# An attention and mixture-of-experts layer on one core: first group of heads projected into stacked rows, another order at the beginning, and the last norm in two pieces

**Profile.** One profiled execution on the slowest core, in us unless ns is written; L12 is line 12 of the kernel. 1 busy time (PEld: TensorE's weight loads), 2 busy tenths in 40 slices (PEclk: granted clock), 3 DMA queues, 4 the chain that ended last, 5 costly groups with the idle time before them and its releaser, 6 DMA issues.

```text
span 276.3 us, 5810 instructions
## 1 busy us (share of the span) xinstructions
PE 234.9 (85%) x1834; PEld 169.5 (61%) x1834; DVE 186.2 (67%) x789; ACT 165.7 (60%) x325; POOL 184.6 (67%) x333
## 2 busy tenths in 40 slices
PE   0661986986999998999989968999959997999983
PEld 0531654664665866667757745767747875777751
DVE  1424859599958897978869698474724678575650
ACT  2420675755777587776785658575457466644651
POOL 3503988678998899978996689433653553566561
PEclk9995799799999999999999999999989999999997
DMA  6917300272000560003746100022321350270011
GB/s 176 356 36 201 90 1 0 57 199 55 0 2 1 127 182 2 2 0 79 179 130 185 51 7 1 2 76 90 112 73 51 103 152 2 105 224 19 2 38 38
DMA packets 16030, 22.15 MB, mean 80 GB/s; under 512 B 2880, under 2 KB 7104, under 8 KB 15872
## 3 DMA queue, kind: packets, MB, share of 16 engines
q1 hardware_dynamic: 16000, 21.78, 27.6%
HBM read 12.20 MB, written 1.18 MB: 48 GB/s over the span
## 4 chain that ended last, share of the span: by engine, by line
PE 61%; DVE 12%; POOL 9%; ACT 9%; issue 4%; DMA 2%; SPq 1%; POOLq 0%; ACTq 0%; DVEq 0%
PE bank L744 61%; DVE sc L584 7%; POOL sc L238 6%; ACT pr L317 2%; POOL act_lo L263 2%; DMA wmod_sb<-in_w_mod 2%; ACT h_t L272 1%; POOL rstd L218 1%; ACT act_hi L430 1%; DMA qk_st<-qk 1%; ACT L447 1%; ACT h_hi L272 1%; SPq L168 1%; DVE mx L584 1%; DVE xn L496 1%
## 5 line engine op out<-in xcount | busy, mean ns | idle before, releaser
L238 POOL TENSOR_SCALAR sc<-sc,mx 128x256 f32<-128x256 f32 x256 | 120.9, 497 | 32.7 <-DVE mx L584 32.7
L584 DVE CUSTOM_DVE_ANT_0 sc<-bank,decay 128x256 f32<-128x256 f32 x256 | 91.5, 419 | 19.2 <-PE bank L744 18.5
L317 ACT ACTIVATE pr<-bank 128x512 f32<-128x512 f32 x128 | 69.5, 595 | 33.2 <-PE bank L744 33.2
L263 POOL TENSOR_TENSOR act_lo<-act,act_hi 128x512 fp32r<-128x512 f32 x36 | 46.4, 1291 | 46.0 <-ACT act_hi L430 46.0
L744 PE MATMUL bank<-id_f,sc 128*128 128x128 f32 x512 | 70.9, 282 | 4.9 <-ACT pr L317 3.3
L744 PEld LDWEIGHTS bank<-id_f,sc 128*128 128x128 f32 x512 | 58.4, 144 | 18.5 <-POOL sc L238 8.3
L709 DVE TENSOR_TENSOR gate_u<-bank,cwb 128x512 f32<-128x512 f32 x32 | 22.0, 688 | 27.4 <-PE bank L744 26.7
L447 ACT ACTIVATE bank<-bank 128x512 f32<-128x512 f32 x32 | 18.6, 582 | 27.5 <-PE bank L744 27.3
L744 PE MATMUL bank<-pr,v_one 128*32 128x256 f32 x512 | 34.6, 388 | 0.0
L744 PE MATMUL bank<-qk_st 32*128 32x256 f32 x256 | 16.8, 337 | 16.7 <-DVE mx L584 11.3
L715 DVE TENSOR_TENSOR act<-gate_u,bank 128x512 f32<-128x512 f32 x36 | 24.7, 687 | 8.7 <-ACT gate_u L451 3.8
(11 more groups left out here) (93 smaller groups left out, 268.0 us busy)
## 6 DMA issues: line engine op xcount, KB each, us to landing
qk_st<-qk SPq DMA_DIRECT2D x64, 128.0 KB, 2.7
cwb<-cw_dram SPq DMA_DIRECT2D x64, 128.0 KB, 2.9
wgu_sb<-in_w_gu SPq DMA_DIRECT2D x1, 1152.0 KB, 7.1
out_dram<-x_all SPq DMA_DIRECT2D x4, 256.0 KB, 2.7
x_all<-in_x SPq DMA_DIRECT2D x1, 768.0 KB, 6.3
wd_sb<-in_w_d SPq DMA_DIRECT2D x1, 576.0 KB, 8.8
wmod_sb<-in_w_mod SPq DMA_DIRECT2D x1, 384.0 KB, 4.2
x_all<-in_x SPq DMA_DIRECT2D x1, 256.0 KB, 2.8
```

What stands on the lines that cost most here:

```text
L238: last = nc.gpsimd.tensor_scalar(sc[:, n % RING, t, :], sc[:, n % RING, t, :], -1.0, mx[:, n % RING, t:t + 1], ALU.mult, ALU.add)
L263: nc.gpsimd.tensor_tensor(act_lo[:, u % FR, :], act[:, u % FR, :], act_hi[:, u % FR, :].bitcast(F32), ALU.subtract).then_inc(s["alo_ok"], 1)
L317: nc.scalar.activation(pr[:, n % RING, :, :].rearrange("p a b -> p (a b)"), ps_t[n % 2][:], ACT.Exp, scale=-1.0).then_inc(s["exp_done"], 1)
L584: last = nc.vector.tensor_tensor_reduce(sc[:, n % RING, t, :], ps_s[n % SB][:, t * SEQ:t * SEQ + SEQ], decay[:, t, :], 1.0, NEG, ALU.mult, ...
```

**Starting point.**

| what | value |
|---|---|
| median of 3 runs | 277.91 us (277.07 to 282.48) |
| the profiled execution, its own time | 278.13 us |
| its span in the profile | 276.3 us |
| PE busy | 234.9 us, 85% of the span |
| DVE, ACT, POOL busy | 186.2, 165.7, 184.6 us (67%, 60%, 67%) |
| chain that ended last | PE 61%, DVE 12%, POOL 9%, ACT 9% |

**Reference program.**

```python
mod = (_silu(c) @ wmod).reshape(8, 6, 1, -1)
sa, ca, ga, sb, cb, gb = (mod[:, i] for i in range(6))      # ga, gb: magnitude at least 0.25
h = _layernorm(x) * (1 + ca) + sa
q, k, v = (h @ W.T + b for each of q, k, v)                 # 16 heads of 8 features
scores = einsum('bqhd,bkhd->bhqk', q, k) * 8 ** -0.5
scores = scores * exp(-alpha * abs(i - j))                  # decay
x = x + ga * (softmax(scores) @ v @ Wo.T + bo)
h = _layernorm(x) * (1 + cb) + sb
shared = silu(h @ Sg) * (h @ Su) @ Sd
probs = softmax(h @ Wr)                                     # 16 experts, the best 2 are kept
routed = sum over e of cw[:, e] * (silu(h @ Wg[e]) * (h @ Wu[e]) @ Wd[e])
x = x + gb * (routed + shared)
```

**Change tried.** Three things are changed together.

The first group of heads of chunk 0 is not stacked by DMA. Its columns of `Wq` and `Wk` are loaded a second time, each repeated four times (`w_first`, 128 KB, `v_first` with biases and masks), so that a projection writes all 128 stacked rows at once. ACT takes the high part in the rows that are to hold a low part (it uses `act_hi` as room), and DVE subtracts it and writes `qk_st`. The other three groups of chunk 0 and all other chunks are stacked by DMA as before.

The beginning is in another order: the modulation weights are loaded and multiplied in two parts (the first two vectors, then the other four); POOL fills `v_one` before the first norm; ACT takes a small exponential right after the first silu; PE computes the first scores before the V projection; DVE writes the low parts of the ordinary projection between the heads of the first quad. On DVE the splits of weights come one quad behind ACT's. In all norms POOL negates the mean before the power.

The last norm on POOL is in two pieces around the eighth unit's `act_lo`, and the steps that use it (ACT, PE, DVE) stand two to four units later. `y_t` shares the room of `res_t`.

```diff
-SPLITS = ((), (), (0,), (1, 2), (3,), (4, 5), (6,), (7, 8))
+SPLITS = ((), (0,), (1,), (2, 3), (4,), (5, 6), (7, 8), ())
...
-        y_t = sb("y_t", [P, CHUNK])
+        y_t = res_t
...
-            for ap, dram in ((ct_sb[:], c_t), (wmod_sb[:], w_mod)):
+            for ap, dram in ((ct_sb[:], c_t), (wmod_sb[:, SA:CA1 + 1, :], w_mod[:, SA:CA1 + 1, :])):
                 sp.dma_start(ap, dram).then_inc(s["ld_mod"], 16)
-            for ap, dram in ((id_f[:], ident), (wa_sb[:], w_attn), (vec_sb[:], vecs)):
+            sp.dma_start(wmod_sb[:, GA_IN:, :], w_mod[:, GA_IN:, :]).then_inc(s["ld_mod_b"], 16)
+            for ap, dram in ((id_f[:], ident), (wf_sb[:], w_first), (vf_sb[:], v_first)):
+                sp.dma_start(ap, dram).then_inc(s["ld_first"], 16)
+            for ap, dram in ((wa_sb[:], w_attn), (vec_sb[:], vecs)):
                 sp.dma_start(ap, dram).then_inc(s["ld_attn"], 16)
...
-                if g == 0 or c == 0:
+                if g == (0 if c else 1):
                     sp.wait_ge(s["qk_lo_ok"], c * 2 + 2)
...
-                    stack(c, g)
+                    if c or g:
+                        stack(c, g)
...
-            def rstd_of(c, mv_, var_, rstd_, ready, mid, done):
+            def rstd_of(c, mv_, var_, rstd_, nmean_, ready, mid, done, neg, shifted):
                 pool.wait_ge(s[ready], c + 1)
                 nc.gpsimd.tensor_scalar(var_[:], mv_[:, :, 1], 1.0, EPS, ALU.mult, ALU.add).then_inc(s[mid], 1)
+                if c:
+                    pool.wait_ge(s[shifted], c)
+                nc.gpsimd.tensor_scalar(nmean_[:], mv_[:, :, 0], -1.0, None, ALU.mult).then_inc(s[neg], 1)
                 pool.wait_ge(s[mid], c + 1)
                 nc.gpsimd.tensor_tensor(rstd_[:], var_[:], nhalf[:], ALU.pow).then_inc(s[done], 1)
...
             pool.wait_ge(s["pool_init"], 1)
-            ln1(0)
             nc.gpsimd.memset(v_one[:], 0.0).then_inc(s["pool_init"], 1)
...
+            ln1(0)
             for i in range(NCHUNK):
                 chunk(i)
...
                     if i == 0 and u == 6:
-                        ln2(NCHUNK - 1)
+                        ln2_root(NCHUNK - 1)
+                    if i == 0 and u == 7:
+                        ln2_shift(NCHUNK - 1)
...
             nc.scalar.activation(silu_c[:], ct_sb[:], ACT.Silu).then_inc(s["silu_ok"], 1)
+            act_e.wait_ge(s["pool_init"], 1)
+            nc.scalar.activation(spare[:], nhalf[:], ACT.Exp)
+            act_e.wait_ge(s["modt_ok"], 2)
+            h1(0)
             act_e.wait_ge(s["ld_decay"], 32)
             act_e.wait_ge(s["nalpha_ok"], 1)
             nc.scalar.activation(decay[:], decay[:], ACT.Exp, scale=nalpha[:, 0:1]).then_inc(s["decay_raw"], 1)
-            act_e.wait_ge(s["modt_ok"], 2)
-            h1(0)
+            for k in range(2):
+                act_e.wait_ge(s["first_mm"], k + 1)
+                nc.scalar.activation(act_hi[:, k, :], ps_t[k][:], ACT.Identity, bias=vf_sb[:, k, 2:3],
+                                     scale=vf_sb[:, k, 1:2]).then_inc(s["first_hi"], 1)
             qk_hi_of(0, 0, ps_m)
...
-                        if u >= 7:
-                            xn_of(c, rstd2, nmr2, xn2, "nmr2_ok", "xn2_ok", ((0, 1), (2, 3))[u - 7])
                     if i == 1:
-                        if u in (1, 2):
-                            h2(c, (u - 1,))
-                        if u == 8:
+                        if u < 2:
+                            xn_of(c, rstd2, nmr2, xn2, "nmr2_ok", "xn2_ok", ((0, 1), (2, 3))[u])
+                        if u in (4, 5):
+                            h2(c, (u - 4,))
+                    if i == 2:
+                        if u == 1:
                             router_exp(c)
...
-                for q in range(QUADS):
+                for q in range(1 if i == 0 else 0, QUADS):
                     head(i, QUAD * q)
...
-                        for k in SPLITS[q]:
+                        for k in SPLITS[q - 1]:
                             split(k)
...
+            for k in range(2):
+                dve.wait_ge(s["first_hi"], k + 1)
+                nc.vector.scalar_tensor_tensor(qk_st[:, k, 0, :], ps_t[k][:], vf_sb[:, k, 0:1],
+                                               act_hi[:, k, :].bitcast(F32), ALU.add,
+                                               ALU.subtract).then_inc(s["first_ok"], 1)
...
+            head(0, 0)
             qk_lo_of(0, 0, ps_m)
-            qk_lo_of(0, 1, ps_t[0])
...
+            head(0, 1)
+            qk_lo_of(0, 1, ps_o)
+            for n in range(2, QUAD):
+                head(0, n)
...
-                if b == 0:
-                    pe.wait_ge(s_st[g], (i + 1) * STACK)
+                if i == 0 and g == 0:
+                    pe.wait_ge(s["first_ok"], 2)
+                elif b == 0:
+                    pe.wait_ge(s_st[g], (i if g == 0 else i + 1) * STACK)
...
             pe.wait_ge(s["silu_ok"], 1)
-            for k, m in enumerate((0, 3, 1, 4, 2, 5)):
+            for k, m in enumerate((SA, CA1)):
                 last = mm(ps_s[0][:, k * NB:k * NB + NB], wmod_sb[:, m, :], silu_c[:])
             last.then_inc(s["modt_mm"], 1)
...
             lnt(0)
+            pe.wait_ge(s["h_ok"], 1)
+            for k in range(2):
+                mm(ps_t[k][:], wf_sb[:, k, :], h_t[:]).then_inc(s["first_mm"], 1)
+            pe.wait_ge(s["ld_attn"], 32)
...
             project(0, 0, ps_m)
-            project(0, 1, ps_t[0])
-            project_v(0, ps_t[1])
-            pe.wait_ge(s["gabo_ok"], 1)
-            pe.wait_ge(s["v_ok"], 1)
+            project(0, 1, ps_o)
+            pe.wait_ge(s["gate_a"], 1)
+            pe.wait_ge(s["bo_ok"], 1)
+            scores(0, 0)
+            project_v(0, ps_t[0])
```

More of the change, by code:

```diff
@@ L47, with build @@
 SA, CA1, SB_, CB1, GA, GB = range(6)
-def build(nc, x, c_t, w_attn, vecs, alpha, w_r, w_gu, w_d, w_mod, lag, ident, out):
+GA_IN, SB_IN, CB_IN, GB_IN = range(2, 6)
+def build(nc, x, c_t, w_first, v_first, w_attn, vecs, alpha, w_r, w_gu, w_d, w_mod, lag, ident, out):
     x_v = x.rearrange("(n p) d -> p n d", p=P)
@@ L67, in build @@
         vec_sb = sb("vec_sb", [P, 4])
+        wf_sb, vf_sb = sb("wf_sb", [P, 2, P]), sb("vf_sb", [P, 2, 3])
         wr_sb = sb("wr_sb", [P, E])
@@ L143, in xs_of, with stack_slot @@
             return x_all[:, c * TT:c * TT + TT, :]
+        def stack_slot(eng, g, slot):
+            bq, bk = SLOT_BLOCKS[slot]
+            eng.dma_start(qk_st[slot:P:SLOTS, :, g, :].bitcast(F32),
+                          qk[32 * g:32 * g + 32, bq:bk + 1:bk - bq, :].bitcast(F32)).then_inc(s_st[g], 16)
         def seq_cols(b):
@@ L166, in stack @@
                     sp.wait_ge(s["s_done"], (c - 1) * STEPS + 8 * g + 8)
-                for slot, (bq, bk) in enumerate(SLOT_BLOCKS):
-                    sp.dma_start(qk_st[slot:P:SLOTS, :, g, :].bitcast(F32),
-                                 qk[32 * g:32 * g + 32, bq:bk + 1:bk - bq, :].bitcast(F32)).then_inc(s_st[g], 16)
+                for slot in range(SLOTS):
+                    stack_slot(sp, g, slot)
             def weights_out(c):
@@ L226, in ln1, with ln2_root, ln2_shift @@
             def ln1(c):
-                rstd_of(c, mv, var_e, rstd, "mv_ok", "vare_ok", "rstd_ok")
-                shift_of(c, mv, nmean, rstd, nmr, "rstd_ok", "nmean_ok", "nmr_ok")
+                rstd_of(c, mv, var_e, rstd, nmean, "mv_ok", "vare_ok", "rstd_ok", "nmean_ok", "nmr_ok")
+                shift_of(c, nmean, rstd, nmr, "rstd_ok", "nmean_ok", "nmr_ok")
             def ln2(c):
-                rstd_of(c, mv2, var_e2, rstd2, "mv2_ok", "vare2_ok", "rstd2_ok")
-                shift_of(c, mv2, nmean2, rstd2, nmr2, "rstd2_ok", "nmean2_ok", "nmr2_ok")
+                ln2_root(c)
+                ln2_shift(c)
+            def ln2_root(c):
+                rstd_of(c, mv2, var_e2, rstd2, nmean2, "mv2_ok", "vare2_ok", "rstd2_ok", "nmean2_ok", "nmr2_ok")
+            def ln2_shift(c):
+                shift_of(c, nmean2, rstd2, nmr2, "rstd2_ok", "nmean2_ok", "nmr2_ok")
             def negdiff(i, q):
@@ L690, in _ @@
             nc.vector.tensor_scalar(ga_bo[:], mod_t[:, GA, :], bo2[:, 0:1], None, ALU.mult).then_inc(s["gabo_ok"], 1)
-            dve.wait_ge(s["lg_init"], 1)
-            dve.wait_ge(s["decay_ok"], 1)
+            late(0, 0)
             for i in range(NCHUNK):
@@ L729, in _ @@
                     if i == 1:
-                        if u == 3:
+                        if u == 6:
                             h2_lo_of(c)
-                        if u == 5:
+                        if u == 7:
                             route_a(c)
-                        if u == 6:
+                        if u == 8:
                             route_b(c)
-                    if i == 2 and u == 0:
+                    if i == 2 and u == 3:
                         route_c(c)
@@ L922, in chunk @@
                 for q in range(QUADS):
-                    scores(i, q)
+                    if i or q:
+                        scores(i, q)
```

(18 more changed lines are left out.)

48 lines of the change are left out of this document (27 added, 21 removed).

**Effect.** New time over old: 0.944, so faster.

The changed kernel takes 261.85 us (median of 4 runs, 261.06 to 263.19), the kernel before, on the same chip, 277.83 (277.07 to 282.48). The ratio is 0.944, with a 95% interval of 0.940 to 0.948: faster by 16.0 us, where 12.9 were forecast (277.91 to 265.0). The time lies inside the range. The 282.48 is an execution in a slower state of the chip, as is one of 277.30 among the experiments; ratios and intervals leave such executions out.

The account below looks back on a forecast made before the run. PE's standing still was taken as the bound, in the beginning, chunk 0 and the feed-forward phase. 278.1 − 5.1 (beginning) − 4.5 (chunk 0) − 3.5 (last norm) = 265.0 us; range 260.5 to 271, with 261 to 269 at 0.73.

Parts of the forecast that it names:

- The three stretches: Where PE stands still: the beginning before 23.54 us, DVE's 7.9 us idle in chunk 0, the feed-forward wait for `nmr`.
- The beginning: Start to third scores: first scores at 16.8 us, third at 26.4 instead of 31.54, so 5.1 us earlier.
- The 2.3 beside it: Beginning, first part of `w_mod`: landing time of 128 KB by the Trainium skill's fixed DMA cost, 2.3 us against 2.7.
- the fill of `v_one`: Beginning, POOL: moved to the queue's front, it costs 0.1 us at most; `xn` without it takes 0.8 to 1.7.
- Chunk 0: Third scores to chunk 1: DVE's 7.9 us of split waits go, 31.7 us becomes 27.2, gain 4.5 (bounds 2 and 5.9).
- The hand count of PE, POOL and DVE: Chunk 0: going through its six quads with the engines' operation lengths came to 26.3 us; 27.2 was taken.
- the stalls would change their name: Rival in chunk 0: PE or POOL sets the pace, all but 1 us comes back, 268.5 us; chance 0.12.
- Chunks 1 to 3: Middle chunks: order kept, nothing added, 0, or up to 1 us lost to another phase.
- The last norm: Feed-forward phase: PE's gap shrinks by 2.2 us, full clock behind it gives 1.4; 3.5 us taken (2.5 to 4.4).
- Loads hold the beginning: Rival: `alpha` lands at 15, group 1's stacks 1 us late, 3.3 of the 5.1 go, 268.3 us; chance 0.06.
- The change doesn't do what it says: Rival in the beginning: the DMA wait only moves to the second group, capping the term at 6.0; counted with the loads.
- The clock: Rival: PE's idling from 18.3 to 22.1 leaves half clock for all of chunk 0, 287 us, slower; chance 0.02.

Follow-up runs that it names:

- the control: The changed kernel run once more, unaltered, as a measure for the other kernels of the second set: 262.46 us, ratio 0.948 to the kernel before; the profiled execution took 260.93.

**Why the prediction was right, point by point.**

**What bounds.** The three stretches were the right ones. Undoing each part, or doing it alone, moved the time (stacked rows, splits and norm undone: 3.4, 7.1 and 3.0 us lost; beginning, splits and norm alone: 6.1, 3.8 and 4.0 gained), and chunks 1 to 3 kept their length.

**The beginning, 5.1 forecast, 6.4 found.** The steps came in the forecast order: `rstd` 6.6, transposes 8.0 (8.3), `alpha` 9.9 (10.5) and hidden, projection 10.3 (10.6), first scores 15.6 (16.8), second 20.6 (22.1), third 25.2 (26.4). Most of the excess over 5.1 is between the projection and the scores: the first two matmuls took 3.45 instead of 3.8, the next two 1.9 instead of 2.4. That much is luck of this execution, whose clock rose early: in the control the first two took 3.78 and the first scores come at 16.20, and in the other traces with this order the first scores come by 16.8, the forecast. The stall moved to DVE as it was said, 5.0 us from the first to the second scores for 5.3. The load of `w_mod`'s first part came after 3.3 us instead of the 2.7 of the working, which `rstd` hid, as the working had it. The 2.3 beside it was further off, and the Trainium skill (DMA: Bandwidth & Descriptors, Anatomy of one DMA) gives that fit for DMAs issued by GpSimd, while these are issued by SP.

One step was wrong in its reason, though the sum didn't notice: *the fill of `v_one`*. It was costed at "0.1 at most", and the time of `xn` without its company at 0.8 to 1.7, as if two engines shared something. It measured 1.11. But had the fill stayed, `xn` would have been held to its end and 3 us of this term would be gone. Before, the same hold cost only 0.6 (1.68 for 1.11), since `xn` stood behind `alpha` and the modulation and began at 9.30, 1.0 before the fill ended. Without the earlier `xn` the earlier fill is thus worth 0.6; with it, 3. The fill at 6.79 and the long `xn` beside its end were where this could have been read.

**Chunk 0, 4.5 forecast, 4.8 found.** The hand count of PE, POOL and DVE was right: it came to 26.3, the forecast took 27.2 to be careful, 26.9 was found here, and 26.1 to 26.4 in the control and in three other traces with this order. In 27 to 52 us PE was busy for 23.8 of 25 us, POOL for 23.1 and DVE for 23.0: there is little left to take there. The rival that the stalls would change their name didn't come.

**Chunks 1 to 3, 0 forecast, 0.1 lost.** Two things cancel here. Chunk 1 took 1.0 less, since the last split's stall stood at its head, and chunk 3 took 1.1 more. There an idling of 1.71 us, which both traces of this kernel have, was followed by a fall of the clock in one and not in the other, as the windows of the first profile (first) and of the control's (second) show:

```profile
150.00:156.00 6.00, 6.00 (x53) 3.97 (x56) 3.86 (x21) 4.32 (x10) 5.81 (x14) 0.73 0.02 5
```

```profile
150.00:156.00 6.00, 5.92 (x72) 4.28 (x65) 5.31 (x31) 5.15 (x12) 5.87 (x13) 1.00 0.02 5
```

Last scores stand 32.5 us behind chunk 3's first in the control, for 33.9 here, and its execution took 1.6 less.

**The last norm, 3.5 forecast, 4.5 found** between the traces, 3.0 and 4.0 in the times, 4.1 and 3.7 in this stretch of the traces of these experiments. The gap gave 2.3 (2.2 forecast), and the clock stayed up behind it as assumed (1.4). What gave the rest isn't traced to a row. That the chain was "in two pieces" counted for nothing: the forecast had the power ahead of `act_lo` as the cost of that piece, and in one piece the gap is longer by the one operation of 0.20 alone.

**The rivals.** *Loads hold the beginning* didn't come (`alpha` 9.9). *The change doesn't do what it says* didn't either, but by little: with the low parts late, third scores wait 1.75 us for the second group's DMAs. *The clock* fell as this rival had it, to 0.50 behind the first scores, and came back by 28 us as the forecast said. Part of its cost stood in the sum: the 4.3 us from the second to the third scores are those of the kernel before (4.16), whose clock was at half there too; 4.6 were found, 4.3 with the idling filled. What was not foreseen is that taking the half clock away gains nothing, since other engines set the pace, and that it did cost time where it stayed until 32 us, as with the low parts late.

**Left open:** why undoing the splits cost 7 us in the median, and 5 at equal clock, where doing them alone gave 3.8, and which runs lose the clock behind an idling of 1.6 to 1.8 us.

**What to carry to other kernels.**

Before a stretch is shortened, look which operations of other engines lie beside it: a long fill on GpSimd, which cost 0.6 us while the step next to it was late, becomes the bound and costs 3 when that step comes early. Price a gap by what stands next behind it; moving the users of a late result by a few units was worth all of the 3 to 4 us here, and cutting its chain nothing. A wait moved from a DMA to an engine pays even where PE then idles at half clock, as long as another engine sets the pace there; where PE was busy all the time at half clock, as behind the late low parts, it cost up to 2.5 us.

**What the hardware showed that was not expected.**

A VectorE tensor-scalar operation from SBUF to SBUF stood still for the whole of a GpSimd fill, 3794 ns for 340. Small ones beside the same fill in the kernel before were not (`nalpha` at 8.74 took 0.15).

The granted clock falls behind some idle stretches of PE and not behind others of the same length. In chunk 0 of the kernel before, 1.79 us of idling ahead of the scores at 47.12 were followed by this:

```profile
48.00:51.50 3.50, 3.50 (x18) 2.10 (x20) 3.17 (x17) 1.88 (x3) 3.50 (x8) 0.52 0.00 0
```

1.71 us in chunk 3 of the changed kernel were followed by 0.73 in one execution and by 1.00 in another, and the 1.70 us before 220.50 by a matmul of 0.47, no fall at all. The one in chunk 3 goes with 1.4 of the 1.6 us by which the two traced executions differ. What decides it no run here shows.

At the very beginning the column of the granted clock doesn't tell the level. It reads 1.00 from 10.5 to 13 us in the control, where the two matmuls with the repeated columns take 3.78 us in four records, while four records of the same shape right behind them take 2.29:

```profile
10.12 3.78 PE L781 MATMUL bank<-h_t,wf_sb 128*128 128x512 f32 x4 [1.17 <-ACT h_t L293]
...
13.98 2.29 PE L781 MATMUL bank<-h_t,wa_sb 128*128 128x512 f32 x4
```

The second group takes 1.96 us in the first profile and up to 2.97 in the other traces of this order, which is most of the spread of the first scores, 15.6 to 16.8.
